# Attention with an adjacency mask: reordering the prelude that prepares weights, V and the scales of the keys

**Profile.** The page is one execution under the profiler, slowest core; times in us unless marked ns, Lnnn a source line. Parts: engine busy times, 40 slices in busy tenths (PEclk is TensorE's granted clock), DMA queues, the critical chain, the costliest instruction groups (busy, mean ns, idle before and its releaser), DMA issues.

```text
span 1546.8 us, 19281 instructions
## 1 busy us (share of the span) xinstructions
PE 1494.4 (97%) x7194; PEld 720.4 (47%) x7194; DVE 1146.6 (74%) x1949; ACT 685.5 (44%) x869; POOL 117.8 (8%) x103
## 2 busy tenths in 40 slices
PE   7886999999999999999999999999999999999998
PEld 3443444555544555555445444444444444444443
DVE  5666688787879778787887557777777777777774
ACT  3355545555555545554544333333333333333332
POOL 0102200000000000100001000111101101011110
PEclk9888999999999999999999999999999999999999
DMA  9459818677775778577585999677666666766654
GB/s 355 125 165 260 207 52 214 175 163 177 182 194 142 198 183 203 151 185 194 148 188 144 283 262 261 174 174 174 174 173 174 174 174 174 174 173 174 174 123 109
DMA packets 425424, 282.31 MB, mean 183 GB/s; under 512 B 363633, under 2 KB 363633, under 8 KB 425074
## 3 DMA queue, kind: packets, MB, share of 16 engines
q1 hardware_dynamic: 425330, 281.07, 69.9%
HBM read 147.86 MB, written 42.99 MB: 123 GB/s over the span
## 4 chain that ended last, share of the span: by engine, by line
PE 87%; DVE 5%; DMA 3%; SPq 2%; issue 2%; ACT 1%; DVEq 0%; ACTq 0%
PE bank L733 41%; PE bank L675 36%; PE bank L645 5%; PE bank L638 2%; PE bank L572 1%; DMA arena<-in_L_gnn_key_dram 1%; PE bank L585 1%; SPq L349 1%; DMA arena<-k_scr 1%; DMA arena<-arena 1%; DVE arena L1072 1%; SPq L427 1%; DVE arena L1057 1%; DVE arena L1051 0%; PE bank L625 0%
## 5 line engine op out<-in xcount | busy, mean ns | idle before, releaser
L733 PE MATMUL bank<-arena 128*128 128x512 f16 x3072 | 705.2, 380 | 3.1 <-DMA arena<-arena 3.1
L675 PE MATMUL bank<-arena 128*128 128x512 f16 x2688 | 625.4, 380 | 4.2 <-DMA arena<-k_scr 3.5
L733 PEld LDWEIGHTS bank<-arena 128*128 128x128 f16 x3072 | 301.0, 98 | 367.5 <-DMA arena<-arena 3.6
L675 PEld LDWEIGHTS bank<-arena 128*128 128x128 f16 x2688 | 262.9, 98 | 318.3 <-DVE arena L1265 5.6
L911 ACT ACTIVATE arena<-arena 128x1024 f32<-128x1024 f32 x128 | 134.9, 1054 | 408.8 <-DVE arena L1280 408.8
L919 ACT ACTIVATE arena<-arena,neg_max 128x2048 f32<-128x2048 f32 x64 | 128.0, 1999 | 133.2 <-DVE neg_max L1299 133.2
L1280 DVE SCALAR_TENSOR_TENSOR arena<-arena,c_all 128x1024 f32<-128x1024 f32 x128 | 168.0, 1313 | 19.3 <-DVE arena L1257 3.2
L1292 DVE CUSTOM_DVE_ANT_0 arena<-arena 128x1024 f32<-128x1024 f32 x128 | 157.4, 1230 | 19.1 <-DVE arena L1289 1.0
L1307 DVE SCALAR_TENSOR_TENSOR arena<-arena 128x1024 f16<-128x1024 f32 x128 | 155.6, 1216 | 4.0 <-ACT arena L933 4.0
L1253 DVE SCALAR_TENSOR_TENSOR arena<-bank,inv_qk,arena 128x512 f32<-128x512 f32 x64 | 48.0, 750 | 138.6 <-PE bank L675 138.6
L933 ACT ACTIVATE arena<-arena 128x1024 f16<-128x1024 f32 x128 | 134.1, 1048 | 4.7 <-DMA arena<-arena 3.7
(11 more groups left out here) (163 smaller groups left out, 893.1 us busy)
## 6 DMA issues: line engine op xcount, KB each, us to landing
arena<-in_adj_dram SPq DMA_DIRECT2D x64, 1024.0 KB, 6.2
q_scr<-arena SPq DMA_DIRECT2D x16, 896.0 KB, 5.9
arena<-q_scr SPq DMA_DIRECT2D x16, 896.0 KB, 5.5
arena<-in_L_gnn_value_dram SPq DMA_DIRECT2D x8, 1024.0 KB, 14.3
arena<-in_x_dram SPq DMA_DIRECT2D x16, 512.0 KB, 4.9
arena<-in_L_gnn_key_dram SPq DMA_DIRECT2D x8, 1024.0 KB, 8.1
arena<-in_L_gnn_key_dram SPq DMA_DIRECT2D x32, 256.0 KB, 3.3
o_scr<-arena SPq DMA_DIRECT2D x32, 256.0 KB, 3.1
```

Source lines behind the costliest of these rows:

```text
L675: ins = nc.tensor.matmul(bank[target][:, :], q7[b % 2][:, hq, qo, f * P:(f + 1) * P], k7[u][:, :, ko, hk, f, :], start=(first and i == 0), ...
L733: last = nc.tensor.matmul(bank[O_BANK + r][:, :], pT[j % 2][:, hp, q % 2 * 4 + k, :], v16[:, t, hv, :], start=(t == 0 and i == 0), stop=(t ...
```

**Timings so far.**

| what | value |
|---|---|
| measured, median of 3 (lowest to highest) | 1548.57 us (1543.41 to 1550.15) |
| the profiled execution: its time, its span | 1548.58 us, 1546.8 us |
| TensorE busy | 1494.4 us, 97% |
| VectorE, ScalarE, GpSimd busy | 74%, 44%, 8% |
| load of Wm, from the chain of waits | 0.74 to 6.49 us, then 2.81 us for its 16 transposes |
| ScalarE, one 128x512 square, one 128x2048 activation | 0.61 us, 1.999 us |
| 0 to 30 us: TensorE busy, granted clock | 21.82 us, 1.00 |
| 30 to 60 us | 26.92 us, 0.90 |
| 60 to 90 us | 21.56 us, 0.76 |
| 90 to 120 us | 27.69 us, 1.00 |
| 120 to 160 us | 27.06 us, 0.79 |
| 160 to 200 us | 37.51 us, 0.96 |
| 200 to 260 us | 55.08 us, 1.00 |
| 260 to 330 us | 69.97 us, 1.00 |
| 330 to 1546 us | 1206.79 us, 1.00 |

**Task.**

```python
def reference(x, adj, key, value, Wq, bq, Wk, bk, Wv, bv, Wm, bm):    # x, key, value: 4096 x 512 f32; adj: 4096 x 4096
    h = jnp.maximum(_layernorm(x, axis=-1), 0.0)
    q = h @ Wq.T + bq
    k = key @ Wk.T + bk
    v = value @ Wv.T + bv
    scores = jnp.einsum('nd,md->nm', q, k) / q.shape[0] ** 0.5
    s = scores * adj
    s = jnp.where(jnp.abs(s) < 1e-05, -1000000000.0, s)
    prob = jax.nn.softmax(s, axis=-1)
    return x + (jnp.einsum('nm,md->nd', prob, v) @ Wm.T + bm)
```

**Patch.** Wm is loaded in four pieces, and the transposes follow piece by piece. ScalarE alone squares the key chunks, whole, and the chunks stand elsewhere in the DMA queue: 3 to 5 ahead of the transpose of h, 6 and 7 ahead of the key jobs. The bound of a key group is the sum of the squares over the group in place of the largest row's (and the power of two above it becomes 2^13 in place of 2^12), by one matmul with ones in place of two with a maximum between them; it stands at steps 2 and 9 in place of 3 to 5 and 16 to 18. The largest element of V is found between other matmuls, the first two V tiles are turned ahead of the bias row, and the key jobs begin one step earlier.

```diff
+    TOP_K = 2.0 ** 13
...
-        KEY_TOP = (3, 16)
+        KEY_TOP = (2, 9)
...
-            return [((i - 6) // 2, (i - 6) % 2)] if 6 <= i < 22 else []
+            return [((i - 5) // 2, (i - 5) % 2)] if 5 <= i < 21 else []
...
-            sp.dma_start(wm_sb, Wm.rearrange("(t p) n -> p t n", p=P)).then_inc(s_wm, 16)
+            for t in range(DT):
+                sp.dma_start(wm_sb[:, t, :], Wm[t * P:(t + 1) * P, :]).then_inc(s_wmt[t], 16)
...
-                    sp.wait_ge(s_ksq_a, 2 * (s - 1))
-                    sp.wait_ge(s_ksq_d, 2 * (s - 1))
+                    sp.wait_ge(s_ksq, s - 1)
...
             load_key(2)
-            transpose_h(0)
             load_key(3)
+            load_key(4)
+            load_key(5)
             sp.wait_ge(s_rows_ps, 3)
             sp.wait_ge(s_asq, DT)
             load_kjob(kjob_tile(2), 2)
-            load_key(4)
-            load_key(5)
+            transpose_h(0)
+            load_key(6)
+            store_v(0)
+            load_key(7)
             load_x(1)
-            store_v(0)
-            store_q(0)
             for j in range(8):
-                if j == 1:
-                    load_key(6)
                 transpose_kjob(j)
                 if j and j + 2 < 8:
                     next_kjob(j + 2)
                 if j == 0:
+                    store_q(0)
                     store_v(1)
                 if j == 2:
-                    load_key(7)
                     store_v(2)
+                if j in (3, 5):
+                    u = (j - 3) // 2
+                    sp.wait_ge(s_ksq, 7 + u)
+                    load_adj(0, u)
                 if j == 4:
                     store_v(3)
-                    for u in range(2):
-                        sp.wait_ge(s_ksq_a, 14 + 2 * u)
-                        sp.wait_ge(s_ksq_d, 14 + 2 * u)
-                        load_adj(0, u)
                 if j == 6:
...
-            pe.wait_ge(s_wm, 16)
-            for i in range(DT):
-                for j in range(DT):
+            for j in range(DT):
+                pe.wait_ge(s_wmt[j], 16)
+                for i in range(DT):
                     last = nc.tensor.transpose(bank[i][:, j * P:(j + 1) * P], wm_sb[:, j, i * P:(i + 1) * P], ident)
-                last.then_inc(s_wmT_ps, 1)
+                    if j == DT - 1:
...
+            pe.wait_ge(s_vcol, 1)
+            nc.tensor.matmul(bank[7][0:1, 0:P], top_col[:, 0:1], ident, start=True, stop=True).then_inc(s_vcolT, 1)
             for j in range(DT):
                 last = nc.tensor.matmul(bank[4][:, :], b_rep[:, 1, j, :], wq_sb[:, j, :],
                                         start=(j == 0), stop=(j == DT - 1))
             last.then_inc(s_rows_ps, 1)
-
+            pe.wait_ge(s_vrow, 1)
+            nc.tensor.matmul(bank[7][:, 256:257], ones[0:1, :], top_row[:, 0:1], start=True, stop=True
+                             ).then_inc(s_vall, 1)
             pe.wait_ge(s_asq, DT)
             pe.wait_ge(s_rows, 3)
-            nc.tensor.matmul(bank[7][:, 0:2 * DT], ones, sq_sums[:, 1:3, :].rearrange("p i f -> p (i f)"),
+            nc.tensor.matmul(bank[6][:, 0:2 * DT], ones, sq_sums[:, 1:3, :].rearrange("p i f -> p (i f)"),
                              start=True, stop=True).then_inc(s_fro_ps, 1)
-            pe.wait_ge(s_vcol, 1)
-            nc.tensor.matmul(bank[6][0:1, 0:P], top_col[:, 0:1], ident, start=True, stop=True).then_inc(s_vcolT, 1)
-            pe.wait_ge(s_bm, 16)
-            for i in range(DT):
-                nc.tensor.matmul(bank[5][:, :], b_rep[:, 2, i, :], wmT[:, i, :], start=(i == 0), stop=False)
-            nc.tensor.matmul(bank[5][:, :], ones[0:1, :], bm_row, start=False, stop=True).then_inc(s_rows_ps, 1)
 
             def v_transpose(i):
                 half, t = place(i)
                 if i < 2:
                     pe.wait_ge(s_val[4], 16)
-                    pe.wait_ge(s_rows, 4 + i)
+                    if i == 0:
...
             def v_product(i):
                 pe.wait_ge(s_vTlo, i + 1)
+                if i == 0:
+                    pe.wait_ge(s_fro, 2)
                 if i == 1:
-                    pe.wait_ge(s_fro, 2)
+                    pe.wait_ge(s_rows, 5)
                 if i >= V_EARLY:
                     pe.wait_ge(s_vlo, i)
...
-            pe.wait_ge(s_vrow, 1)
-            nc.tensor.matmul(bank[6][:, 256:257], ones[0:1, :], top_row[:, 0:1], start=True, stop=True
-                             ).then_inc(s_vall, 1)
             v_transpose(0)
             v_transpose(1)
+            pe.wait_ge(s_bm, 16)
+            pe.wait_ge(s_vread, 1)
+            for i in range(DT):
+                nc.tensor.matmul(bank[7][:, :], b_rep[:, 2, i, :], wmT[:, i, :], start=(i == 0), stop=False)
+            nc.tensor.matmul(bank[7][:, :], ones[0:1, :], bm_row, start=False, stop=True).then_inc(s_rows_ps, 1)
...
                 for g in range(2):
                     if i == KEY_TOP[g]:
-                        pe.wait_ge(s_kcol, g + 1)
-                        nc.tensor.matmul(bank[0][0:1, 0:P], top_col[:, 1 + g:2 + g], ident, start=True, stop=True
-                                         ).then_inc(s_kcolT, 1)
-                    if i == KEY_TOP[g] + 1:
-                        pe.wait_ge(s_krow, g + 1)
-                        nc.tensor.matmul(bank[0][:, 256:257], ones[0:1, :], top_row[:, 1 + g:2 + g], start=True,
-                                         stop=True).then_inc(s_kall, 1)
+                        if g == 0:
+                            pe.wait_ge(s_alo, DT)
+                        else:
+                            pe.wait_ge(s_kscale, 1)
+                        pe.wait_ge(s_ksq, 4 * g + 4)
+                        nc.tensor.matmul(bank[0][:, 0:4], ones, key_sq[:, 4 * g:4 * g + 4], start=True, stop=True
+                                         ).then_inc(s_kall, 1)
...
-                for r in range(2):
-                    nc.scalar.activation(key_in[s % 2][:, r, :], key_in[s % 2][:, r, :], ACT.Square,
-                                         accum_out=key_sq[:, 4 * s + r:4 * s + r + 1]).then_inc(s_ksq_a, 1)
+                nc.scalar.activation(key_flat[s % 2], key_flat[s % 2], ACT.Square, accum_out=key_sq[:, s:s + 1]
+                                     ).then_inc(s_ksq, 1)
...
             square_weights(0, 1, s_a_ps, s_asq)
+            key_squares(0)
+            key_squares(1)
             relu(0)
-            key_squares(0)
-            scale_weights(0, a_pair, 1, sc_a, s_ahi)
+            key_squares(2)
             v_rows_hi(0)
             v_rows_hi(1)
+            scale_weights(0, a_pair, 1, sc_a, s_ahi)
             for i in range(V_EARLY):
                 v_rows_hi(i + 2)
                 v_hi(i)
-                if i == 0:
-                    key_squares(1)
-                if i == 1:
-                    key_squares(2)
-                if i == 2:
-                    key_squares(3)
-                if i in (8, 10, 12, 14):
-                    key_squares(i // 2)
+                if i in (0, 2, 4, 6, 7):
+                    key_squares((3, 0, 4, 0, 5, 0, 6, 7)[i])
...
-            def key_squares(s):
-                dve.wait_ge(s_key[s % 2], 16 * (s // 2 + 1))
-                for r in range(2, 4):
-                    dve.nop(nofuse=True)
-                    nc.vector.tensor_tensor_reduce(out=key_in[s % 2][:, r, :], in0=key_in[s % 2][:, r, :],
-                                                   in1=key_in[s % 2][:, r, :], scale=1.0, scalar=0.0,
-                                                   op0=ALU.mult, op1=ALU.add,
-                                                   accum_out=key_sq[:, 4 * s + r:4 * s + r + 1]).then_inc(s_ksq_d, 1)
-
...
-            def key_column(g):
-                dve.wait_ge(s_ksq_a, 8 + 8 * g)
-                dve.wait_ge(s_ksq_d, 8 + 8 * g)
-                nc.vector.tensor_reduce(top_col[:, 1 + g:2 + g], key_sq[:, GT * g:GT * (g + 1)], axis=AX.X, op=ALU.max
-                                        ).then_inc(s_kcol, 1)
...
             def key_scale(g):
                 dve.wait_ge(s_kall, g + 1)
-                nc.vector.tensor_scalar(bound_sq[:, 1 + g:2 + g], bank[0][:, 256:257], 1.0001, 1e-30, ALU.mult, ALU.max
+                link(nc.vector.tensor_reduce(key_total[:, g:g + 1], bank[0][:, 0:4], axis=AX.X, op=ALU.add))
+                nc.vector.tensor_scalar(bound_sq[:, 1 + g:2 + g], key_total[:, g:g + 1], 1.0001, 1e-30, ALU.mult, ALU.max
                                         ).then_inc(s_bound, 1)
                 dve.wait_ge(s_root, 4 + g)
-                link(scales_from(sc_k[g], TOP_QK))
+                link(scales_from(sc_k[g], TOP_K))
...
+            dve.wait_ge(s_vcolT, 1)
+            nc.vector.tensor_reduce(top_row[:, 0:1], bank[7][0:1, 0:P], axis=AX.X, op=ALU.max).then_inc(s_vrow, 1)
...
+            nc.vector.tensor_copy(sc_val[:, 0:1], bank[7][:, 256:257]).then_inc(s_vread, 1)
...
-            dve.wait_ge(s_rows_ps, 3)
```

(95 more changed lines are left out.)

**Forecast.** TensorE, busy 97% of the span, was taken to set the end, with only waiting to win back. Gains of 5 + 2 + 10 + 5 + 1 or 2, less 2 for squares, made 22 us: 1526 us, range 1513 to 1540.

**Outcome.** New time over old: 0.9915, so faster.

The changed kernel takes 1535.45 us (median of 6 runs, 1530.91 to 1536.58) against 1549.03 us (6 runs, 1543.41 to 1550.15) for the kernel before. The ratio is 0.9915, with a 95% interval of 0.9895 to 0.9934. The profiled executions have spans of 1534.8 and 1546.8 us, with TensorE busy for 1491.5 and 1494.4 us.

What follows compares the result with a forecast made beforehand.

Steps and rivals of the forecast that it cites:

- The wait for the first key bound: First key maximum: four chunks issued ahead of h's transpose give back about 10 us (8.44 waiting, about 2.1 slow product).
- The scale of V: Before the V loop: first tiles turned ahead of the bias row fill the 3.08 us gap, about 5 us back.
- Wm in pieces: Wm's load: pieces hide most of the 2.81 us of its transposes behind the load, about 2 us won.
- the second bound: Second key maximum: 3.14 us and a cold product, about 5 us; most goes with last chunks loaded before key transposes.
- the last stall: Wait for the fourth key job: a tighter loop asks for it sooner; 1 or 2 us counted in the sum.
- ScalarE's squares: Whole squares, about 2 us each, replace shared halves; cost perhaps 1 us once or twice, 2 us subtracted.
- a wait of 7.97 us that stays: Wait for the fourth key job, its load behind a transpose holding the DMA queue 8.66 us; counted as staying, mainly.
- its unlikely other side: V loop: ScalarE waits for chunks, eight transposes pace at 8.66 us each; 7 us more lost, 1556 us; slower 0.05.

**Why the prediction was right in its direction and too large.**

Forecast were 1526 us (1513 to 1540) and a gain of 22 us; measured were 1535.45 us and 13.6 us, ratio 0.9915 (0.9895 to 0.9934). Between the two traces the first scores start 11.7 us earlier, and everything behind them is as long as before. The range held the result, but of its four terms one was right in part by luck, one had the wrong sign, and the last won nothing in these traces.

**The main cause.** Of the 11.7 us, 8.4 us are won between the second V product and the projection of h (23.41 us before, 15.00 us after). The kernel before waited 8.44 us for the first key bound, because the square of key chunk 0 stood in the list of VectorE behind the first V tiles (done at 67.54 us, ScalarE's half at 50.30 us). That held the buffer for chunk 2, whose load held the DMA queue until 67.63 us, with the transpose of h and chunk 3 behind it. The changed kernel squares chunks as they land and issues chunk 2 at 44.10 us; TensorE's wait is 1.52 us. With the squares put back late, on top of the old place for h's transpose, the projection starts 7.2 us later and the kernel takes 1545.75 us (ratio 0.9973), against 1538.30 us (0.9927) with only h's place put back. Squaring early is thus the largest piece, 7.4 us of the total. The order of the queue moves the projection by 6.0 us, 4.6 of them its own, of which the first scores keep 2.6; its effect on the total, 2.85 us, is within the noise. This split is that of putting back the queue first; late squares with the new queue were not run. And with both put back this stretch takes 26.58 us, 3.2 us more than in the kernel before, so the rest of the change here (ScalarE alone squares, a sum in place of a maximum) wins nothing while the squares are late.

**The wait for the first key bound: right place, half the reason.** The forecast was 10 us, since a chunk was issued behind the transpose of h. The trace has 8.4 us. The queue's order alone does not explain it: putting it back gives a wait of 4.71 us, not 8.44. What the prediction missed was that the transpose itself, with h ready near 62 us, was issued at 68.11 us behind a load that waited for a square. The gain was also smaller by waits of 1.52 and 0.98 us that came in its place, for the low halves of the folded weights and for h, transposed behind four chunks.

**The scale of V: right in the traces, in part by luck.** About 5 us were forecast, 5.5 us are in the traces (3.08 us of waiting, and a product of 4.85 us that takes 2.75 us). The reason given, the tiles ahead of the bias row, is 3.2 us of it: with that order alone put back, 13.22 us pass from the small matmul that spreads V's largest element to the second V product, with the new order 10.02 us in six traces. The rest, finding that element earlier, is 0.6 to 2.2 us. From the second folding product to that small matmul the changed kernel's trace has 23.8 us; in four kernels with the same matmuls there TensorE's clock was low for longer and it took 25.5 us. With these the gain at this place is 3.8 us.

**Wm in pieces: wrong sign.** The prediction gave it 2 us, for transposes hidden behind the load. It costs 1.7 us between the traces: TensorE stands 0.69 us between the pieces and 1.98 us for Wv, and the product behind it takes 16.34 us instead of 13.97. With Wm in one load it takes 13.97 us again, and the next product starts at 26.09 us, against 27.07 to 28.42 us in the six traces with pieces. That kernel took 1531.73 us (ratio 0.9885, 0.9865 to 0.9906), not clear of the changed kernel's interval. The step that failed is that an earlier start was counted as an earlier end: Wv lands near 10 us in both kernels, so there was less than 1 us to win.

**The second key bound and the rest of the V loop: the step that failed most in the traces.** Forecast were 5 us for the second bound and 1 or 2 for the last stall, less 2 for ScalarE's squares, so 4 to 5 us; the traces give -0.5 us (91.64 us from the projection to the scores before, 92.14 us after). The step that failed is that the waits for the second bound were counted as won, while the key jobs set the pace beside them. The waits for the second bound (3.14 us, then 1.83 us) did go. Others took their place: TensorE now waits 5.86, 1.96, 3.02 and 4.23 us in this stretch, the third behind VectorE's statistics of x, the others with ScalarE standing for a key job. These jobs, each a load, GpSimd's differences, halves by two engines and a transposing DMA, come one in 9.6 us (eight transposes issued between 95.5 and 162.8 us), while two steps of the V loop, which use one job, need 6.1 us (2 x 3.03). The packets of the DMA engines fill 1.01 of the time from 98 to 160 us. The prediction had kept this only as a wait of 7.97 us that stays, and as its unlikely other side; it is the limit of the whole stretch, and it took in what was won there. With the transposing mode taken out of these DMAs, the bytes the same and the first key group left untransposed, the stretch from the projection to the scores takes 83.07 us instead of 92.14, and the kernel 1527.99 us (ratio 0.9862, 0.9845 to 0.9880). I had also blamed the load's place behind a transpose that holds the queue for 8.66 us. With those loads issued by GpSimd, the fourth job's 6.5 us sooner counted from the projection, its data came 0.3 us later and the kernel took 1537.02 us (ratio 0.9916). So for this job the place in the queue was not the cause. That the DMA engines are short fits both runs but rests on the fourth job in the main: of the four later loads GpSimd issued two no more than 0.5 us sooner than SyncE had, one 2.4 us sooner with its data 0.2 us sooner, and the last 4.8 us sooner with its data 5.4 us sooner.

**What stays open.** The stretch from the projection to the scores took 86.7 to 92.1 us in five traces of kernels that differ only ahead of it, the changed kernel's being the longest. So single traces do not settle how much of a gain ahead of the stretch gets through it, nor by how much the forecast for it failed: the 0.5 us that the changed kernel loses there is one draw of these, and against the 91.64 us of the kernel before the other four give 2.1 to 5.0 us won. By the medians the forecast of 22 us was 8.4 us too high; 3.7 us of this lie at Wm and 1.6 us at the first bound, which leaves 3 to 4 us for this stretch, an estimate. What VectorE's statistics of x cost in the middle of it (a wait of 3.02 us in the changed kernel, 4.95 us with the copied jobs) was not tried apart.

**What to carry to other kernels.**

Where a few buffers feed a long queue, look at what frees the first buffer: a small operation of an engine that nobody waits for can hold the load that holds the queue. Count an earlier start of a stage only up to the landing of the next input it needs, and add the slow matmuls behind any new gap. Before a wait is counted as won, find the slowest repeating chain of steps that runs beside it (here one key job in 9.6 us against 6.1 us of matmuls) and look at the DMA share of that stretch; here, at 1.0, issuing a load 6.5 us sooner won nothing. And compare a stage between several traces of kernels that do the same in it, before its gain is put down to an edit.

**What the runs showed of the hardware.**

A gap of a few us brings slow matmuls, and the record shows the clock fall within it. Near 2 us it goes either way: behind a wait of 1.96 us in the changed kernel the product takes 4.44 us, behind one of 1.97 us in the kernel before 2.75 us. In the changed kernel the granted clock goes to 0.50, which is 1.2 of 2.4 GHz, during the wait of 5.86 us, and the product behind it takes 4.29 us in place of 2.75 (windows: stretch, length, busy time and instructions of TensorE, its weight loads, VectorE, ScalarE and GpSimd, granted clock, DMA share, GB/s):

```profile
115.00:117.00 2.00, 0.00 (x0) 0.00 (x0) 0.00 (x0) 0.11 (x1) 1.78 (x3) 1.00 1.19 217
117.00:119.00 2.00, 0.00 (x0) 0.00 (x0) 0.93 (x1) 2.00 (x3) 0.00 (x0) 0.57 0.90 223
119.00:121.00 2.00, 0.93 (x5) 0.86 (x6) 2.00 (x4) 1.80 (x4) 0.49 (x1) 0.50 0.99 370
121.00:123.00 2.00, 2.00 (x6) 0.74 (x5) 2.00 (x3) 0.48 (x1) 2.00 (x3) 0.50 0.66 255
123.00:125.00 2.00, 2.00 (x8) 0.85 (x7) 0.37 (x1) 0.85 (x1) 1.03 (x2) 0.73 0.93 177
```

The Trainium skill, "TensorE: Matmul & The Clock Gate", section "What's actually happening", has two states of the clock, 1.2 and 2.4 GHz, with the slow one as the default that activity lifts; these rows agree.

The clock also fell where TensorE was never idle, near the end of 40 matmuls with one column (41.29 to 45.91 us) and behind them, in the changed kernel to a mean of 0.72:

```profile
44.00:50.00 6.00, 6.00 (x25) 3.56 (x25) 4.90 (x19) 3.41 (x5) 4.20 (x7) 0.72 0.99 306
```

The eight 128x512 matmuls behind them took 5.00 us there. In the kernel with the key jobs copied, which does nothing else before 96 us, the clock was at 0.50 from 47 to 50 us and they took 6.03 us. From the second folding product to the end of these matmuls traces of kernels that do the same differ by 1.7 us.

At the start of the kernel the record of the clock doesn't tell it:

```profile
10.00:12.00 2.00, 1.89 (x3) 0.86 (x4) 1.23 (x7) 0.00 (x0) 0.00 (x0) 1.00 1.02 426
12.00:14.00 2.00, 2.00 (x4) 0.97 (x3) 1.21 (x7) 0.00 (x0) 0.00 (x0) 1.00 1.01 419
14.00:16.00 2.00, 2.00 (x5) 0.75 (x5) 0.00 (x0) 0.00 (x0) 0.00 (x0) 1.00 1.01 385
```

The clock reads 1.00, and yet 3, 4 and 5 matmuls fall into the 2 us windows, where the kernel before has 6 and 7 in the last two. Durations of matmuls were the better witness there.
